# TensorE's recurrence as one loop of four steps from step 0, and v's rows in runs of eight tiles

## What was changed

All 32 steps now run in one loop of nine passes on PE. The loop's body holds four steps, under conditions on the pass. Pass 0 branches over the four steps and runs only `x_gates` of step 0, which stands at the body's end; passes 1 to 8 run the steps. Semaphores get a head start, so that their counts suit a loop that begins one pass earlier, and two waits in `x_gates` go. The v product is under a condition too: it is left out until there is a v to make, so it runs in passes 4 to 8. The embedding's product moves from behind step 2 to behind step 3. After the last step the body runs one more `x_gates`, which nothing reads, and two warm products less follow it. Separately, y_ring's columns, and so v's rows in DRAM and vblk, are ordered with the eight tiles innermost, so that a row of four batch rows' worth is read in runs of eight tiles; the copy into y_ring becomes two instructions for one.

```diff
-EMB_STEP = 2
-LOOP_FROM, LOOP_STEPS = 3, 4
-LOOP_TURNS = (T - 1 - LOOP_FROM) // LOOP_STEPS
+EMB_STEP = 3
+V_LAG = 3
+TURN_0 = V_LAG + 1
...
 LOW_FROM, LOW_PARTS = 14, 8
...
-WARM_END = 4
+WARM_END = 2
...
-        vblk = sb("vblk", [P, NT, BT, HEADS, DE])
+        vblk = sb("vblk", [P, BT, NT, HEADS, DE])
...
-        v_tok = v_dram.rearrange("(t n m) e -> m t n e", n=NT, m=BT)
+        v_tok = v_dram.rearrange("(t m n) e -> m t (n e)", n=NT, m=BT)
...
                 sp.wait_ge(d_vst[part], 16 * (end - first))
                 for m in range(BT):
-                    sp.dma_start(vblk[32 * m + G * first:32 * m + G * end, :, m, :, :].rearrange("t n h e -> t n (h e)"),
+                    sp.dma_start(vblk[32 * m + G * first:32 * m + G * end, m, :, :, :].rearrange("t n h e -> t (n h e)"),
...
-                act.wait_ge(p_v, q + 2)
+                if q >= 1:
+                    act.wait_ge(p_v, q)
                 act.wait_ge(v_yT, G * q + G)
-                act.activation(y_ring[:, :, :].rearrange("p a (t b) -> p a t b", t=G),
-                               yT[:, :, :, G * q:G * q + G].rearrange("p a b t -> p a t b"), ACT.Copy).then_inc(a_ring, 1)
+                for a in range(A):
+                    act.activation(y_ring[:, a, :].rearrange("p (t m n) -> p t m n", t=G, m=BT),
+                                   yT[:, a, :, G * q:G * q + G].rearrange("p (n m) t -> p t m n", m=BT), ACT.Copy).then_inc(a_ring, 1)
 
             def v_out(q):
                 ps = psV_odd if q in (5, 7) else psV
...
+                act.wait_ge(p_v, q + 1)
                 act.activation(v_rows[:, q, :, 0:DH], ps.rearrange("p (h d) -> p h d", d=DH), ACT.Copy).then_inc(a_v, 1)
 
...
+            dve.memset(ssq[:, :], 0.0).then_inc(a_ss, 2 * G)
+            dve.memset(ms[:, 0:1], 0.0).then_inc(v_ms, 2)
...
-                dve.transpose(xT[:, t % 2, :, :].rearrange("p a b -> p (a b)"), X[:, t, :]).then_inc(v_xT, 1)
+                dve.transpose(xT[:, t % 2, :, :].rearrange("p a b -> p (a b)"), X[:, t, :]).then_inc(v_xT, 1 + G if t == 0 else 1 if t < T - 1 else 2)
...
-            dve.transpose(hT[:, 0, :, :].rearrange("p a b -> p (a b)"), H[:, 0, :]).then_inc(v_hT, 1)
+            dve.transpose(hT[:, 0, :, :].rearrange("p a b -> p (a b)"), H[:, 0, :]).then_inc(v_hT, 1 + G)
...
-            def x_gates(t, k, reused):
+            def x_gates(t, k):
 
                 pr, pn, pz = by_gate(psR[k]), by_gate(psN[k]), by_gate(psZ[k])
-                if reused:
-                    pe.wait_ge(a_z, t - 1)
-                    pe.wait_ge(v_npre, t - 1)
                 for ps, gates in ((pr, slice(0, 1)), (pn, slice(1, 3)), (pz, slice(3, 4))):
                     pe.matmul(ps, to_jb[0:BIAS_ROWS, :], bias3[0:BIAS_ROWS, gates, :], start=True, stop=False, skip_group_check=True)
                 pe.wait_ge(v_xT, t + 1)
@@ -803,56 +804,59 @@
             pe.wait_ge(c_warm, 1)
             for k in range(WARM):
                 pe.matmul(banks[3], warm[:, 0:P], warm[:, :], start=True, stop=True, skip_group_check=True)
-            pe.wait_ge(c_to_jb, 5)
-            pe.wait_ge(c_bias, 9)
-            pe.wait_ge(d_wih, 16 * J)
-            x_gates(0, 0, False)
-            pe.wait_ge(d_whh, 16 * J)
-            for t in range(LOOP_FROM):
-                h_gates(t, t % 2)
-                x_gates(t + 1, (t + 1) % 2, t >= 1)
-                if t == EMB_STEP:
-
+            pe.wait_ge(c_same, 1 + J)
+
+            def step(turn, s):
+                t = turn * G + s
+                h_gates(t, s % 2)
+                x_gates(t + 1, 1 - s % 2)
+
+            with pe.Fori(0, T // G + 1) as turn:
+                with pe.If(turn > 0):
+                    pe.wait_ge(d_whh, 16 * J)
+                    step(turn, 0)
+                    with pe.If(turn > 1):
+                        pe.wait_ge(a_ss, turn * G + G)
+                        pe.wait_ge(v_ms, turn + 1)
+                        pe.matmul(psM[:, :], same_b[:, :], ssq[:, :],
+                                  start=True, stop=True, skip_group_check=True).then_inc(p_ss, 1)
+                    step(turn, 1)
+                    with pe.If(turn > V_LAG):
+                        pe.wait_ge(d_wv, 16 * J)
+                        pe.wait_ge(a_ring, turn * A + A)
+                        pe.wait_ge(a_v, turn + 1)
+                        pe.matmul(psV, y_ring[:, 0, :], Wv[:, 0, :], start=True, stop=False, skip_group_check=True)
+                    step(turn, 2)
+                    with pe.If(turn > V_LAG):
+                        pe.matmul(psV, y_ring[:, 1, :], Wv[:, 1, :], start=False, stop=True,
+                                  skip_group_check=True).then_inc(p_v, 1)
+                with pe.If(turn > 0):
+                    step(turn, 3)
+                with pe.If(turn == 1):
                     pe.wait_ge(c_condT, 1)
                     pe.wait_ge(d_emb, 16 * (J + 3))
                     for a in range(A):
                         last = tiles(by_gate(psE), condT[:, a, :], wemb[:, a, :, :], a == 0, a == A - 1)
                     last.then_inc(p_E, 1)
-            pe.wait_ge(c_same, 1 + J)
-            with pe.Fori(0, LOOP_TURNS) as turn:
-                for s in range(LOOP_STEPS):
-                    t = turn * LOOP_STEPS + (LOOP_FROM + s)
-                    k = (LOOP_FROM + s) % 2
-                    h_gates(t, k)
-                    x_gates(t + 1, 1 - k, True)
-                    if s == 1:
-                        pe.wait_ge(a_ss, turn * G + G)
-                        pe.wait_ge(v_ms, turn + 1)
-                        pe.matmul(psM[:, :], same_b[:, :], ssq[:, :],
-                                  start=True, stop=True, skip_group_check=True).then_inc(p_ss, 1)
-                    if s == 2:
-                        pe.wait_ge(d_wv, 16 * J)
-                        pe.wait_ge(a_ring, turn + 1)
-                        pe.wait_ge(a_v, turn + 1)
-                        pe.matmul(psV, y_ring[:, 0, :], Wv[:, 0, :], start=True, stop=False, skip_group_check=True)
-                    if s == 3:
-                        pe.matmul(psV, y_ring[:, 1, :], Wv[:, 1, :], start=False, stop=True,
-                                  skip_group_check=True).then_inc(p_v, 1)
-            h_gates(T - 1, (T - 1) % 2)
+                with pe.If(turn == 0):
+                    pe.wait_ge(c_to_jb, 5)
+                    pe.wait_ge(c_bias, 9)
+                    pe.wait_ge(d_wih, 16 * J)
+                    x_gates(G, 0)
 
             def v_products(q):
 
                 ps = psV_odd if q in (5, 7) else psV
-                pe.wait_ge(a_ring, q + 3)
-                pe.wait_ge(a_v, q + 2)
+                pe.wait_ge(a_ring, A * (q + 1 + TURN_0))
+                pe.wait_ge(a_v, q + TURN_0)
                 for a in range(A):
                     last = pe.matmul(ps, y_ring[:, a, :], Wv[:, a, :], start=(a == 0), stop=(a == A - 1))
                 last.then_inc(p_v, 1)
 
             keep_open(WARM_END, psY)
             q = T // G - 1
-            pe.wait_ge(a_ss, T)
-            pe.wait_ge(v_ms, q + 1)
+            pe.wait_ge(a_ss, 2 * G + T)
+            pe.wait_ge(v_ms, q + 3)
             pe.matmul(psM[:, :], same_b[:, :], ssq[:, :],
                       start=True, stop=True, skip_group_check=True).then_inc(p_ss, 1)
...
-                                         vblk[:, n, :, h, :], start=True, stop=True)
+                                         vblk[:, :, n, h, :], start=True, stop=True)
```

More of the change, by code:

```diff
@@ L41 @@
 EPS = 1e-6
-EMB_STEP = 2
-LOOP_FROM, LOOP_STEPS = 3, 4
-LOOP_TURNS = (T - 1 - LOOP_FROM) // LOOP_STEPS
+EMB_STEP = 3
+V_LAG = 3
+TURN_0 = V_LAG + 1
+V_LOOPED = T // G - V_LAG
 WARM = 7
@@ L49 @@
 LOW_FROM, LOW_PARTS = 14, 8
-V_LOOPED = LOOP_TURNS - 2
 BIAS_GROUPS = (0, 64, 96)
@@ L259, in v_store @@
             def v_store(q, part):
-                sp.wait_ge(a_v, q + 4)
+                sp.wait_ge(a_v, q + 2 + TURN_0)
                 sp.dma_start(v_dram[P * q:P * q + P, :], v_rows[:, q, :, :].rearrange("p h e -> p (h e)")).then_inc(d_vst[part], 16)
@@ L337, in _ @@
             pool.wait_ge(c_bias, 9)
-            pool.memset(y_ring[:, :, :], 0.0).then_inc(a_ring, 2)
-            pool.memset(v_rows[:, :, :, DH:DE], 1.0).then_inc(a_v, 3)
+            pool.memset(y_ring[:, :, :], 0.0).then_inc(a_ring, A * TURN_0)
+            pool.memset(v_rows[:, :, :, DH:DE], 1.0).then_inc(a_v, 1 + TURN_0)
             def v_zeros(k):
-                pool.memset(vblk[:, k, :, :, :], 0.0).then_inc(c_v, 1)
+                pool.memset(vblk[:, k // 2, BT * (k % 2):BT * (k % 2) + BT, :, :], 0.0).then_inc(c_v, 1)
             def y_low(n):
@@ L349, in _ @@
             for q in range(T // G):
-                pool.wait_ge(v_ms, q + 2)
+                pool.wait_ge(v_ms, q + 4)
                 pool.tensor_tensor(rms[:, G * q:G * q + G], ms[:, G * q:G * q + G], half[:, G * q:G * q + G],
@@ L402, in sum_squares @@
                 if t >= 2:
-                    act.wait_ge(a_ss, t - 1)
```

(15 more changed lines are left out.)

## The program it belongs to

```python
def cell(h, x):
    i_r, i_z, i_n = jnp.split(x @ W_ih + b_ih, 3, axis=-1)
    h_r, h_z, h_n = jnp.split(h @ W_hh + b_hh, 3, axis=-1)
    r = jax.nn.sigmoid(i_r + h_r)
    z = jax.nn.sigmoid(i_z + h_z)
    n = jnp.tanh(i_n + r * h_n)
    h_new = (1.0 - z) * n + z * h
    return (h_new, h_new)
x = x + scan(cell, cond, x)
scale, shift = jnp.split(cond @ W_emb + b_emb, 2, axis=-1)
xn = rms_norm(x, g_norm) * (1.0 + scale) + shift
q, k, v = xn @ W_qkv                       # 16 heads of 16
o = softmax(rms_norm(q, g_q) @ rms_norm(k, g_k).T * d ** -0.5) @ v
x = x + o + o @ W_out
```

## Where the time went without the edit

| | |
|---|---|
| median of 3 runs | 148.24 us (147.62 to 149.32) |
| the profiled execution | 147.55 us, span 145.5 us |
| PE busy | 124.7 us, 86% of the span |
| VectorE (DVE) busy | 106.5 us, 73% |
| ScalarE (ACT) busy | 70.6 us, 49% |
| share of the chain that ended last | PE 39%, DVE 33%, issue 10%, ACT 9% |

### Profiler output for the unedited kernel

How to read it: one execution, slowest core, us unless ns; L and a number is a source line. 1 busy time by engine, 2 the same in 40 slices (tenths; PEclk the granted TensorE clock), 3 DMA queues, 4 the chain that set the end, 5 groups by cost and what they waited for, 6 DMA issues and landing times.

```text
span 145.5 us, 9132 instructions
## 1 busy us (share of the span) xinstructions
PE 124.7 (86%) x3906; PEld 93.4 (64%) x3906; DVE 106.5 (73%) x456; ACT 70.6 (49%) x262; POOL 39.0 (27%) x61
## 2 busy tenths in 40 slices
PE   4996955878998998989989989989999697998752
PEld 2454744656777777768777777658886575665431
DVE  2164644565888889999899888783795679999961
ACT  0311412322425455546364545467649895998410
POOL 6510000076066020200200102039535220641221
PEclk9999999999999999999999999999999999999999
DMA  0872630059500004000021010035714980112112
GB/s 18 249 211 65 171 93 11 0 115 214 129 21 0 0 2 110 0 29 12 0 77 36 0 38 0 2 98 135 174 56 55 121 193 6 36 41 77 38 36 72
DMA packets 15852, 9.98 MB, mean 69 GB/s; under 512 B 10200, under 2 KB 14808, under 8 KB 15832
## 3 DMA queue, kind: packets, MB, share of 16 engines
q1 hardware_dynamic: 15416, 8.92, 25.7%
q10 hardware_dynamic: 416, 0.81, 2.0%
HBM read 6.51 MB, written 3.21 MB: 67 GB/s over the span
## 4 chain that ended last, share of the span: by engine, by line
PE 39%; DVE 33%; issue 10%; ACT 9%; DMA 4%; ACTq 3%; DVEq 0%
PE bank L770 13%; PE psS L770 10%; DMA Whh<-in_L_cond_W_hh_dram 4%; PE bank L837 3%; DVE qkss L697 3%; DVE sm L712 3%; DVE mx L708 3%; PE bank L839 3%; DVE H L654 3%; DVE psS L644 3%; DVE rh L642 3%; DVE hT L657 3%; ACT sq L468 2%; ACT r_sb L433 2%; DVE o_n L726 2%
## 5 line engine op out<-in xcount | busy, mean ns | idle before, releaser
L351 POOL TENSOR_TENSOR rms<-ms,half 128x4 f32<-128x4 f32 x8 | 8.1, 1010 | 69.8 <-DVE ms L567 69.8
L433 ACT ACTIVATE r_sb<-bank 128x64 f32<-128x64 f32 x32 | 7.1, 223 | 38.4 <-PE bank L770 38.4
L770 PE MATMUL psS<-Wih,xT 128*32 128x64 f32 x1024 | 20.8, 219 | 3.2 <-issue 3.2
L770 PE MATMUL psS<-Whh,hT 128*32 128x64 f32 x1024 | 20.5, 219 | 0.6 <-issue 0.6
L770 PEld LDWEIGHTS psS<-Wih,xT 128*32 128x32 f32 x1024 | 17.0, 110 | 3.5 <-issue 3.5
L770 PE MATMUL bank<-Whh,hT 128*32 128x64 f32 x512 | 13.9, 225 | 4.8 <-DVE hT L657 3.2
L770 PEld LDWEIGHTS psS<-Whh,hT 128*32 128x32 f32 x1024 | 16.9, 110 | 0.7 <-issue 0.7
L642 DVE TENSOR_TENSOR rh<-psS,r_sb 128x64 f32<-128x64 f32 x32 | 7.2, 224 | 13.6 <-ACT r_sb L433 11.6
L770 PEld LDWEIGHTS bank<-Whh,hT 128*32 128x32 f32 x512 | 8.8, 109 | 11.5 <-DVE hT L657 10.0
L770 PE MATMUL bank<-Wih,xT 128*32 128x64 f32 x512 | 14.0, 225 | 0.3 <-issue 0.3
L484 ACT ACTIVATE k<-bank,row_mask 128x256 f32<-128x256 f32 x32 | 12.5, 479 | 0.0
(11 more groups left out here) (118 smaller groups left out, 278.4 us busy)
## 6 DMA issues: line engine op xcount, KB each, us to landing
v_scratch<-v_rows SPq DMA_DIRECT2D x8, 136.0 KB, 1.8
x_scratch<-X SPq DMA_DIRECT2D x16, 64.0 KB, 2.0
x1tok<-x_scratch SPq DMA_DIRECT2D x1, 1024.0 KB, 9.1
out_dram<-fin SPq DMA_DIRECT2D x8, 128.0 KB, 1.7
Wih<-in_L_cond_W_ih_dram SPq DMA_DIRECT2D x4, 192.0 KB, 3.8
Whh<-in_L_cond_W_hh_dram ACTq DMA_DIRECT2D x4, 192.0 KB, 5.1
vblk<-v_scratch SPq DMA_DIRECT2D x4, 170.0 KB
X<-in_x_dram SPq DMA_DIRECT2D x4, 160.0 KB, 3.2
```

Source lines behind the costliest of these rows:

```text
L351: pool.tensor_tensor(rms[:, G * q:G * q + G], ms[:, G * q:G * q + G], half[:, G * q:G * q + G], ALU.pow).then_inc(g_rms, 1)
L433: act.activation(r_sb[:, :], psR[t % 2], ACT.Sigmoid).then_inc(r_and_hn, 1)
L770: last = pe.matmul(ps[32 * j:32 * j + 32, :, :], stationary, moving[:, :, C * j:C * j + C], start=start, stop=stop, skip_group_check=True)
```

## Timing with the edit

The kernel now needs 3.2% more time.

The changed kernel is slower: 153.64 us median (151.8 to 154.29, 4 runs) against 148.06 us (147.62 to 149.32, 4 runs), a ratio of 1.032 with a 95% interval of 1.020 to 1.044.

The account below looks back on a forecast made before the run. In the recurrence PE and the chain from gates to state take turns, with early stops for new code. 148.24 - 3.77 (stops) + 1.6 (pass 0) - 0.4 (v products) = 145.7 us, in 80% of cases 143.2 to 149.4 us.

Parts of the forecast that it names:

- Its branches are hidden: Before step 0's h products: pass 0's branches fit in PE's 0.86 us idle for W_hh, unless code must be fetched.
- one stop of 1.6 us for all of pass 0: Where pass 0 jumps over the middle of the body: one long stop of about 1.6 us left, added to the time.
- The way to slower that the prediction named: Both pass 0 jumps stop about 1.6 us before step 0, first real pass stops as before: 151 us; slower by over 1%: 0.15.
- Straight code as the cause of the early stops: Steps 0 to 6: three long stops, 3.77 us, are PE waiting for new code; less straight code takes them away.
- The branches of later passes fit mostly into the idle time: Later loop passes: branches mostly fit PE's 0.45 us idle before the h products, no term in the sum.
- The v products of zeros, 0.10 us for each of four halves: Two passes lose v products of zeros, four halves of 0.10 us each, 0.4 us saved.
- Off the chain: The copy in two pieces, vblk's order and the shorter warm-up lie off the chain, no term in the sum.

## Review

### Why the prediction was wrong

The main cause is pass 0 of the loop. It branches over the steps into code that TensorE (PE) had not read yet; PE stood still for 5.26 us before step 0's x products and for 1.20 us inside them, and step 0's h products began at 19.75 us where they began at 11.98. With pass 0 alone taken out, and all the rest of the change kept, the kernel took 145.45 us, ratio 0.981 to the kernel before (0.975 to 0.987); with it, 153.64 us, ratio 1.032 (1.020 to 1.044).

- **"Its branches are hidden" behind the wait for W_hh: this is the step that failed.** The prediction set 0.86 us of idle time against the branches, and its sum had one stop of 1.6 us for all of pass 0, in the middle of the body. The runs show 7.77 us more before step 0 in its place, 6.46 us of them in the two stops. There are two jumps, because the condition stands twice, and each pays a read of its own before step 0. With the two conditions merged into one the x products began at 12.44 us and not 16.20; with the loop entered only when W_hh had landed they began at 20.03 us with two jumps and at 17.11 us with one. So the second jump cost 2.9 to 3.8 us, and the first about 4.4 us at late entry, the loop's start included. The two didn't overlap: in the changed kernel their 16 KB packets on q8, the queue that brings PE's code, came some 3.5 us apart. The Trainium skill, "Runtime: NRT & Kernel Launch", section "Instruction fetch mechanics", says that a taken branch to a target outside the current window of two pages forces a fetch of the target page before execution goes on. The trace agrees with the stall: a packet came some 3 us before each of these stops ended. The same section gives PE 128 KiB for code, 2048 instructions, beside that window of two pages of 256. Here the loop kept more than two pages: a pass has some 400 matmuls and 400 weight loads, and from 36 to 97 us no packet came on q8, in the kernel before or in the changed one.
- **The way to slower that the prediction named was this one, with the wrong sizes.** It had two stops of 1.6 us ahead of step 0 and as many stops in the first real pass as before, 151 us. The first part was far larger, 7.77 us to step 0; the second did not come, for in the changed kernel no packet of code came between 17 and 30.5 us, so nothing that pass 0 jumped over had to be read behind it. The range ended at 149.4 us, below the time of that rival.
- **Straight code as the cause of the early stops: right, but the term was too small.** The prediction counted three stops of 1.65, 1.54 and 0.58 us up to step 6, 3.77 us. Each ends 2 to 3 us after a packet of code, and so do two more: 0.28 us in step 1, and 0.90 us in step 6, later than the prediction looked. The profile puts the last one down to the z gate of ScalarE (kernel before):

```profile
28.42 0.22 ACT L437 ACTIVATE z_sb<-psS 128x64 f32<-128x64 f32 x1 [1.01 <-PE psS L770]
...
31.75 0.20 PE L781 MATMUL bank<-bias,to_jb 100*128 100x64 bf16 x1 [0.90 <-ACT z_sb L437]
```

  But the wait there asks for the z gate of step 5, which was done at 28.64 us, and for a sum that VectorE makes in step 5, done by 28.68; a packet of code came at 29.0 to 29.5 us. So the waits that the change takes out of `x_gates` cost nothing there. Against seven steps of 2.36 us the kernel before lost 21.42 - 16.52 = 4.90 us from step 0 to step 7, and the five stops are 4.95 us. The changed kernel lost 18.17 - 16.52 = 1.65 us: 1.12 us at half the clock in steps 0 and 1, which took 3.05 and 2.79 us, and 0.55 us where the first real pass ends. With pass 0 out the first real pass stopped for 1.90 us; with the embedding's product moved as well it stopped for 0.16, 1.42 and 0.89 us. That the first is near the prediction's 1.6 us is chance, for the 1.6 us stood for a jump.
- **"The branches of later passes fit mostly into the idle time": wrong.** Where one pass ends and the next begins, PE had 0.45 us of idle time, and step 0's h products come up to 0.40 us late all the same: the step takes 2.70 to 2.76 us instead of 2.36 at the six later crossings, 2.30 us in all. With pass 0 and its conditions out a pass took 9.63 us, what four steps took before the change, with the embedding's condition still at that place. So it is the conditions for pass 0 that cost this, at the pass's end and at its beginning: merging the one between steps 2 and 3 into the first left the crossing at 2.71 to 2.77 us. Which of the two at the crossing costs more was not tried.
- **The v products of zeros, 0.10 us for each of four halves: as sized, as far as it can be read.** With pass 0 out, step 7 to step 31 took 57.64 us against 57.83 before the change, 0.2 us for the two halves that lie in it. The other two lie among the early stops.
- **Off the chain: half right.** With v's rows in runs of eight tiles and the copy in two pieces, the time from the projections of q and k to the end stayed what it was, 47.37 us against 47.31. The end of the recurrence lost 0.43 us with the useless x products, the loop's end and two warm products in front of the last sum of squares; 0.17 us of it stayed with pass 0 out, so 0.26 us go with pass 0's conditions.

The sum of what was measured is 7.77 us up to step 0, less 3.25 from there to step 7, and 2.09 to step 31, 0.43 to the projections and 0.06 behind them: 7.1 us, the difference of the profiled spans of 152.6 and 145.5 us. What stays open is why a jump costs about 3 to 4.4 us where a stop in straight code was 0.16 to 1.90 us. The packets allow one reading that was not tested by itself: in the kernel before, each of the five packets came 0.5 to 2.7 us before PE stopped, so straight code is asked for while PE still runs what it has, and only the rest of the read is seen, while behind a jump PE waits for all of it.

### What to carry to other kernels

Take straight code out of a loop's way, but don't let an engine that others wait for branch forward over code that it has not run: put what comes first ahead of the loop, in order, and let the loop begin at its first instruction. Here that alone turned 153.64 us into 145.45. When a trace has stops that nothing releases, look in the DMA view for the packets of the instruction queue: each tells when a piece of code came. A releaser that was done long before the engine goes on is not the cause. The 0.86 us for which PE waited for W_hh could not hide the jumps, since behind them it was PE's own program that was missing.

### What was not expected of the hardware

- Fewer jumps can cost more reads. With one jump over four steps the instruction queue q8 brought 11 packets, with two jumps over three and one it brought 9, at early and at late entry alike; with one jump the second real pass then stopped for 2.59 us (2.31 at late entry) on code that earlier passes had run.
- The granted clock of a stretch can miss what the matmuls show. With one warm product the profile gives a clock of 1.000 for the whole run, but 16 matmuls of step 0 took 0.65 us at 18.27 us, as in the changed kernel at a granted clock of 0.50, and 0.43 us from step 2 on. The records of the clock begin only at 22.0 us in that run.
- A stop can come with a loss of clock besides its own time: behind the one stop of 1.90 us with pass 0 out, step 3's matmuls ran at a granted clock of 0.50 until about 24 us, in the one execution that was profiled. The three others had a mean granted clock of 0.998 to 1.000, and the kernel before kept the full clock through stops of 1.65 and 1.54 us.
